# Graph attention on one core: the first head's second projection, one step later

## What was changed

On TensorE, project of a group's first head (unit index divisible by 8 within the layer) is issued with a lag of 8 steps behind its pair and not 7. So it stands behind the attend of the group's last pair (m = 3), which is issued at the same step, and not ahead of it. The projections of m = 1, 2 and 3 keep their lag of 7, and no other engine's list changes.

```diff
             for n in range(START, STOP):
                 if pair_at(n - 2) is not None:
                     attend(pair_at(n - 2))
-                j = pair_at(n - 7)
-                if j is not None and kinds[2 * j][0] == 1:
-                    project(j)
+                for lag in (7, 8):
+                    j = pair_at(n - lag)
+                    if j is not None and kinds[2 * j][0] == 1 and (lag == 8) == (kinds[2 * j][2] % 8 == 0):
+                        project(j)
                 for s in range(B):
                     at = front(n, s)
                     if s:
```

## The program it belongs to

```python
def _gat_heads(x, adj, W, a):
    O = W.shape[-1]
    Wh = jnp.einsum('bnf,hfo->bhno', x, W)
    f1 = jnp.einsum('bhno,ho->bhn', Wh, a[:, :O])
    f2 = jnp.einsum('bhno,ho->bhn', Wh, a[:, O:])
    e = f1[:, :, :, None] + f2[:, :, None, :]
    e = jnp.where(e > 0, e, LEAKY_ALPHA * e)
    e = jnp.where(adj[None, None] > 0, e, NEG_INF)
    attn = jax.nn.softmax(e, axis=-1)
    return jnp.einsum('bhnm,bhmo->bhno', attn, Wh)
...
h = jax.nn.elu(_gat_heads(enc_inputs, adj, W_heads, a_heads))
h = jnp.transpose(h, (0, 2, 1, 3)).reshape(B, N, -1)
out = _gat_heads(h, adj, W_out[None], a_out[None])[:, 0]
out = jax.nn.elu(out)
...
```

## The kernel as it stood

| | |
|---|---|
| median of 3 runs | 1901.22 us |
| profiled execution, its own time | 1900.6 us |
| its span | 1898.8 us |
| PE (TensorE matmul) busy | 1656.0 us, 87% |
| DVE (VectorE) busy | 1472.8 us, 78% |
| ACT (ScalarE) busy | 1392.4 us, 73% |
| POOL (GpSimd) busy | 1027.7 us, 54% |
| chain that ended last | PE 43%, DVE 18%, DMA 11%, ACT 9%, issue 9% |

### One profiled run, no edit

One profiled execution on the slowest core, in us unless ns is written; L12 is line 12 of the kernel. 1 busy time (PEld: TensorE's weight loads), 2 busy tenths in 40 slices (PEclk: granted clock), 3 DMA queues, 4 the chain that ended last, 5 costly groups with the idle time before them and its releaser, 6 DMA issues.

```text
span 1898.8 us, 34621 instructions
## 1 busy us (share of the span) xinstructions
PE 1656.0 (87%) x12568; PEld 1277.1 (67%) x12568; DVE 1472.8 (78%) x2459; ACT 1392.4 (73%) x1789; POOL 1027.7 (54%) x1414
## 2 busy tenths in 40 slices
PE   6679888989989899898999899898998889987856
PEld 4448765777767777586676777676775776766644
DVE  6787877878797888877887787978788788787553
ACT  4088886869768797678867698687976798698550
POOL 2055563556465565655556564656556555576341
PEclk9799989999999899998999899998999999999988
DMA  6156793578756885677946887668846777688562
GB/s 216 39 117 103 126 179 66 99 110 161 132 96 107 129 177 94 101 97 138 172 89 108 113 167 127 95 112 126 180 90 107 92 140 145 108 136 126 95 95 40
DMA packets 713292, 225.57 MB, mean 119 GB/s; under 512 B 678784, under 2 KB 706432, under 8 KB 712992
## 3 DMA queue, kind: packets, MB, share of 16 engines
q1 hardware_dynamic: 704160, 214.92, 63.2%
q0 software_dynamic: 8960, 8.42, 3.8%
HBM read 38.54 MB, written 16.94 MB: 29 GB/s over the span
## 4 chain that ended last, share of the span: by engine, by line
PE 43%; DVE 18%; DMA 11%; ACT 9%; issue 9%; POOL 3%; SPq 2%; DVEq 0%; ACTq 0%; POOLq 0%
PE ps L1156 15%; DMA pt_hi<-p_hi 8%; PE ps L1184 7%; PE ps L1177 7%; PE ps L1178 7%; DVE p_lo L942 5%; DVE xr L935 4%; PE ps L1197 4%; ACT p_hi L817 2%; ACT xr L804 2%; PE ps L1276 2%; ACT xr L810 2%; ACT eq L823 1%; DVE stats_y L1051 1%; DVE val_lo L1039 1%
## 5 line engine op out<-in xcount | busy, mean ns | idle before, releaser
L1177 PE MATMUL ps<-pt_hi,val_hi 128*128 128x256 f16 x2048 | 471.2, 276 | 28.3 <-DVE eq L955 15.9
L817 ACT ACTIVATE p_hi<-xr,rden 128x1024 f16<-128x1024 f32 x320 | 365.3, 1142 | 164.3 <-POOL rden L738 91.9
L1178 PE MATMUL ps<-pt_hi,val_lo 128*128 128x256 f16 x2048 | 470.4, 276 | 0.0
L942 DVE SCALAR_TENSOR_TENSOR p_lo<-xr,rden,p_hi 128x1024 f16<-128x1024 f32 x320 | 409.9, 1282 | 17.2 <-ACT p_hi L817 17.1
L810 ACT ACTIVATE xr<-xr,shift 128x1024 f32<-128x1024 f32 x320 | 364.6, 1139 | 0.0
L736 POOL TENSOR_SCALAR den<-sums 128x1 f32<-128x1 f32 x320 | 142.0, 444 | 405.1 <-ACT xr L810 403.7
L749 POOL TENSOR_SCALAR zt<-mx,f1h 128x1 f32<-128x1 f32 x256 | 208.3, 813 | 243.5 <-DVE mx L935 240.5
L804 ACT ACTIVATE xr<-xr,f1h 128x1024 f32<-128x1024 f32 x256 | 292.6, 1143 | 63.8 <-DVE mx L935 62.7
L935 DVE CUSTOM_DVE_ANT_0 xr<-cat,mask_add 128x1024 f32<-128x1024 f32 x256 | 311.7, 1218 | 14.2 <-DMA cat<-f_rows 7.3
L738 POOL TENSOR_TENSOR rden<-den,minus_one 128x1 f32<-128x1 f32 x320 | 288.2, 901 | 26.6
L1184 PE MATMUL ps<-pt_lo,val_hi 128*128 128x256 f16 x2048 | 267.8, 274 | 4.0 <-DMA pt_lo<-p_lo 3.9
(11 more groups left out here) (185 smaller groups left out, 3260.8 us busy)
## 6 DMA issues: line engine op xcount, KB each, us to landing
cat<-f_rows SPq DMA_DIRECT2D x32, 512.0 KB, 4.8
out<-xx SPq DMA_DIRECT2D x32, 256.0 KB, 2.9
out<-big POOLq DMA_DIRECT2D x32, 256.0 KB, 5.2
xx<-in_x SPq DMA_DIRECT2D x28, 256.0 KB, 4.8
pt_hi<-p_hi SPq DMA_TRANSPOSE x320, 3.3
pt_lo<-p_lo SPq DMA_TRANSPOSE x320, 3.2
adj_i<-in_adj SPq DMA_DIRECT2D x4, 1024.0 KB, 10.8
f2o<-f2o_rows SPq DMA_DIRECT2D x8, 512.0 KB, 4.5
```

Of the source, the lines that this page charges most:

```text
L817: nc.scalar.activation(p_hi[:, k % P_SLOTS, :], xr[:, k % X_SLOTS, :], ACT.Copy, scale=rden[:, k % 8:k % 8 + 1]).then_inc(hi_done, 1)
L942: nc.vector.scalar_tensor_tensor(p_lo[:, k % P_SLOTS, :], xr[:, k % X_SLOTS, :], rden[:, k % 8:k % 8 + 1], p_hi[:, k % P_SLOTS, :], ALU.mu ...
L1177: nc.tensor.matmul(to, vh, hi, start=t == 0, stop=False)
L1178: nc.tensor.matmul(to, vl, hi, start=False, stop=False)
```

## Expected

At the group boundaries the prediction took the chain of waits to run from ScalarE's valo_hi through VectorE's yy, not TensorE, and counted about 2 us of gain: 1901.2 - 2 = 1899 us, range 1889 to 1909.

## On the chip

Slower: a run takes 0.98% more time than it did.

| | before | after |
|---|---|---|
| median | 1902.1 us, 4 runs (1899.51 to 1907.97) | 1921.62 us, 4 runs (1919.9 to 1923.31) |
| ratio | | 1.0098, 95% interval 1.0072 to 1.0124 |
| profiled execution: span | 1898.8 us | 1919.0 us |
| PE busy | 1656.0 us | 1660.1 us |
| PE not busy (span less busy) | 242.8 us | 258.9 us |

The change makes the kernel slower by 1.0%, 19.5 us between the medians. TensorE executes the same matmuls. Between the two profiles its idle time grew by 16.1 us and its busy time by 4.1 us. One of the runs of the kernel before that stand beside the experiments, 2665.12 us, was in a slow state and is left out of their ratios, which are also not the quotients of the medians.

What follows compares the result with a forecast made beforehand.

Steps and rivals of the forecast that it cites:

- TensorE's wait for f12o is not where the time goes: At group boundaries, removing TensorE's 75.1 us in 17 waits gains almost nothing; VectorE's 151.8 us idle for valo_hi stays.
- The product can start at most 1.98 us earlier, and TensorE is through with product and projection about 0.7 us earlier; over all the waits this is a small gain: At the boundary read, the product must wait for elu, ending 643.50; 11 us on TensorE over 17 waits, about 2 counted.
- The chain passes by TensorE there: At the boundary read, the chain of waits runs from valo_hi through VectorE's yy, so only about 2 us were counted.
- The way to "slower" that was named: Third head's ht_hi waits for the late projection: 1.32 us at each of 24 boundaries, 1933 us; chance of slower 0.16.

## Review

### Why the prediction was wrong

**The main cause.** The change takes 1.3 us of TensorE's work out of time in which TensorE had to wait anyway, and puts them into stretches in which TensorE is never idle and the next engines wait for what stands behind. With twelve matmuls of the same size added at the new place, and the projection left at the old one, the kernel took 1917.75 us, 1.0102 times the kernel before; the change itself took 1921.62 us, 1.0098 times. So work in the new place costs the whole loss, and in the old place it had cost nothing: with ten of the projection's twelve matmuls left out there the kernel got no faster (1906.06 us against 1898.54).

**Where it costs.** At the boundary of the second group of a batch: with the change made there alone the kernel took 1909.25 us, 1.0057 times before, 1.2 us in each of six batches by the trace, plus what the measurement leaves uncertain (0.36% to 0.78%). At the first and the third group alone it cost nothing (0.9999, 0.9988 to 1.0009). What is left, 0.98% - 0.57% = about 0.4% or 8 us, falls to the fourth group; this is a difference of runs, and the change wasn't tried there alone. The trace shows 9.7 us there over the eight batches, 1.0 us in three of them and -0.6 to 4.0 us in the others.

The largest of these delays, where the first batch passes into the second, shows an attention product at a lower clock. In TensorE's timeline after the change it stands behind a longer idle time:

```profile
275.46 0.37 PE L1177 MATMUL ps<-pt_hi,val_hi 128*128 128x256 f16 x1 [4.50 <-DMA pt_hi<-p_hi]
```

Before, this product began after an idle time of 0.89 us, behind the projection. The stretch of the product (stretch, its length, busy us of the engines with their instructions, granted clock, DMA share, GB/s), before and then after:

```profile
274.30:279.69 5.39, 5.39 (x50) 4.82 (x51) 5.20 (x9) 5.39 (x7) 5.11 (x7) 1.00 0.87 168
```

```profile
275.46:283.45 7.99, 7.99 (x50) 6.16 (x51) 7.69 (x14) 7.99 (x11) 5.47 (x8) 0.67 0.70 136
```

The product takes 7.99 us and not 5.39, at a mean granted clock of 0.67 and not 1.00, so for most of it at the lower of the two levels (1.2 GHz, not 2.4). With the 1.3 us of the projection behind it the next elu comes 3.9 us later. The Trainium skill, page "TensorE: Matmul & The Clock Gate", section "What's actually happening", says that the lower level is the default and that activity lifts it; these two rows agree. But the clock didn't fall only because this projection moved. With the change at the first and third groups alone, the projection stood ahead of the same product as before, behind 1.99 us of idle time, and the product followed after another 1.20 us; it took 7.95 us all the same:

```profile
275.84:283.79 7.95, 7.95 (x50) 6.04 (x51) 7.30 (x14) 7.95 (x11) 5.08 (x8) 0.67 0.73 138
```

The next elu was 2.6 us later there, and over its ten runs that kernel was no slower than before. How much of the 3.9 us the moved projection causes therefore stays open.

**"TensorE's wait for f12o is not where the time goes": right.** The 75.1 us of waiting for f12o vanished and became waits for elu (16.4 to 50.3 us) and for yy (47.9 us). At the boundary that the prediction read, the third group's of the third batch, the attention product began 1.22 us earlier and no later elu gained by it.

**"The product can start at most 1.98 us earlier, and TensorE is through with product and projection about 0.7 us earlier; over all the waits this is a small gain": the step that failed.** It was read at one boundary, where TensorE idled for 7.31 us, and taken for all of them. TensorE waited for f12o 17 times, almost all at the third and fourth groups, and there are 24 boundaries inside the batches alone. In the six batches that lose 1.2 us at the second group, TensorE didn't wait for f12o there at all: the projection ran right behind the product before it, and the next product began 0.2 us after elu's end. So the product gained 0.14 us, and all that follows lost 1.19 us. The sum needed a term for each kind of boundary: about zero for the first and third group, and for the second and fourth the projection's 1.32 us less what the product gains.

The 0.7 us didn't come out at the boundary that was read either. The projection was counted at 1.32 us, but behind the idle time it had taken 2.74 us, at a granted clock of 0.50. After the change only eight transposes stand between the idle time and the product, which runs at 0.72 in place of 0.91. The stretch of the projection and that of the product before, and then the product after:

```profile
641.24:643.98 2.74, 2.74 (x13) 2.03 (x14) 2.70 (x7) 2.64 (x5) 0.88 (x2) 0.50 0.89 208
645.48:651.44 5.96, 5.96 (x51) 5.15 (x50) 5.74 (x11) 5.96 (x8) 4.44 (x6) 0.91 0.73 143
```

```profile
652.13:659.55 7.42, 7.42 (x51) 5.82 (x50) 7.20 (x14) 7.01 (x10) 5.17 (x6) 0.72 0.63 123
```

TensorE's next projection began at 660.71, or 652.84 once the 7.87 us are taken off by which elu is late there, and so 1.6 us later than before (651.28). It cost nothing there: with the change at the first and third groups alone the time stayed the same (0.9999).

**"The chain passes by TensorE there": right where it was read, wrong elsewhere.** Between 586 and 604 us the chain of waits of the kernel before runs through TensorE alone, with the projection in it as a link of its own:

```profile
595.63 1.32 PE ps L1197 x12
```

This row was in the view that the prediction drew on. A link there says that TensorE is the engine that sets the end in that stretch, so that work added to it counts nearly in full. It doesn't say that taking this link out would save 1.32 us: the product behind it had to wait for elu, which ended only 0.2 us before the product began.

**The way to "slower" that was named had the wrong mechanism, and its size was over half too large.** It had one projection, 1.32 us, lost at each of 24 boundaries, 32 us against the 19.5 us measured, by way of ht_hi of the third head, which waits for the late projection. In the trace ht_hi waited for TensorE for 5.7 us in six places, and at the second group's boundary of the third batch not at all: it starts at 611.66, which is 605.41 once the 6.25 us are taken off by which all is late there, to the hundredth where it started before (605.41). The matmuls added at the new place cost as much without touching ht_hi. The loss is TensorE's own order: x1 and wh stand behind the projection. The Trainium skill, page "PSUM — Partial Sum Buffer", section "Engine vs sequencer instructions", says that matmuls start and complete in program order; the trace agrees, as x1, the task of the next batch at the second group's boundary, begins 1.19 us later although it needs nothing of the projection.

**What stays open.** With the projection shortened to two matmuls the move still cost 7.8 us between the medians, 1906.06 against 1913.89. The traces put this at the fourth group's boundary, where attention products ran at a lower clock, up to 8.2 us long. For the change itself, no run separates how much of the loss at this boundary is the clock and how much the place of the projection. The place alone can do it: with the twelve matmuls added there, this boundary lost 9.2 us over the eight batches, while no attention product at it took longer than 6.2 us. And both shortened kernels had one DMA transpose 0.3 to 1.6 us longer in five of the batches, for which no run here gives a reason.

### What to carry to other kernels

Idle time of an engine ahead of a wait is a place where work is free; before work is moved out of it, see where it lands, and price it by the stretch behind the new place: nothing if the engine idles there, nearly all of its length if it doesn't. A wait that recurs has kinds: one boundary of each kind must be read, the ones without a wait too, since there a move that removes waiting can only cost. And when a wait vanishes, look for the next thing that the engine needs from the same producer; here elu stood right behind f12o in VectorE's order, so 75.1 us of waiting turned into 82 us of other waits (33.9 us more for elu, 47.9 us for yy).

### What the runs showed of the hardware that was not expected

An attention product took 7.99 us in place of 5.39 (granted clock 0.67 in place of 1.00) behind an idle time of 4.50 us, and 7.95 us behind two idle times of 1.99 and 1.20 us with the projection between them. At the boundary that the prediction read, the twelve matmuls of a projection took 2.74 us behind 7.31 us of idle time, at a granted clock of 0.50, where they take 1.32 us at full clock. And less work on TensorE didn't help the kernel before: with 320 matmuls fewer, TensorE's busy time fell by 27.3 us, the mean granted clock from 0.950 to 0.944, and the time rose by a factor of 1.0031 (1.0016 to 1.0046).
